# The mixing stage of a routed tree FFN with x transposed once per block, and padding copied in DRAM

### Which function is being tuned?

```python
def _L0_ffn_ref(x, w1s, b1s, w2s, b2s):      # x: layer-normed h
    flat_x = x.reshape(B * S, D)
    for _ in range(DEPTH + 1):               # 8 levels of a binary tree
        score = einsum('td,td->t', flat_x, w1s[current]) + b1s[current]
        choice = ((sign(score) + 1) / 2).astype(int32)
        current = current * 2 + choice + 1
        ...
    path_weights = gelu(abs(logits), approximate=False)
    for i in range(DEPTH + 1):
        t_i = einsum('td,tdo->to', flat_x, w2s[nodes_i]) + b2s[nodes_i]
        out = out + t_i * path_weights[:, i][:, None]
```

### What was edited?

Before the scatter GpSimd copies x next to itself, so a row of the table holds x twice and is 208 words long instead of 144. The fill rows are written once to a spare block, behind which the tree's weights are loaded; then the spare block is copied to the 32 regions from DRAM to DRAM, one contiguous piece each. Two constants are made in addition, a two-byte identity and a selection tile.

In mix_blocks TensorE transposes x once per block (twice x is 128 columns), and the rest of the row once. The 12 path weights are split into three two-byte parts (high, middle, low), for up to eight blocks in one instruction each: two activations of ScalarE and three operations of VectorE. The parts of a pair are transposed together, and 12 matmuls with the selection tile spread them, summed in PSUM, over the channels. VectorE multiplies these in PSUM by the transposed x, 768 columns at a time, and writes the operand of the mixing, which is as before. The rows have 32 places instead of 8, the output 16 instead of 8, the id copies of GpSimd are gone, and the loops are written out.

The diff, first of scan_and_route, then the new lines of mix_blocks alone:

```diff
@@ -736,21 +736,21 @@
 NODES = 255
 LEVELS = 8
 NT = TILES * 4
-ROW = 144
+ROW = 208
 UNITS = 12
 GRP = 32
 BLK = 128
 TOKENS = B * TOK
 NBLK = (TOKENS + GRP * (BLK - 1)) // BLK
 NBLK += -NBLK % 8
-X0, P0, H0, ID0 = 0, 64, 76, 140
+X0, P0, H0, ID0, K0 = 0, 128, 140, 204, 80
 KT = 7
 REG = TOKENS // BLK + 1
 SPARE = GRP * REG
 CHN, QC = TILES // 2, 8
 
 
-def scan_and_route(nc, ctx, A, h1, avg, cen, wt, gid, row0, ident, rows_d):
+def scan_and_route(nc, ctx, A, h1, avg, cen, wt, gid, row0, ident, ident_b, sel, rows_d):
 
     def sb(name, shape, dt=F32):
         return ctx.enter_context(nc.sbuf_tensor("r_" + name, shape, dt))
@@ -834,9 +834,8 @@
             sp.dma_start(dst, src).then_inc(table, 16)
             n += 16
         sp.wait_ge(consts, CONST_ALL)
-        heads = rows_d[0:SPARE * BLK, :].rearrange("(g r) c -> r g c", g=GRP)
-        sp.dma_start(heads[0:BLK - 1, :, :], fill[0:BLK - 1, :].rearrange("p (o c) -> p o c", o=1).broadcast_to([BLK - 1, GRP, ROW])).then_inc(filled, 16)
-        sp.dma_start(rows_d[SPARE * BLK:SPARE * BLK + BLK, :], fill[:, :]).then_inc(filled, 16)
+        spare = rows_d[SPARE * BLK:SPARE * BLK + BLK, :]
+        sp.dma_start(spare, fill[:, :]).then_inc(filled, 16)
         w2 = A["w2T"]
         for l in range(6):
             k, side = l // 2, l % 2
@@ -856,14 +855,18 @@
         for l in range(6):
             n0, cn = 2 ** l - 1, 2 ** l
             r = GRP // cn
-            q = P0 - 16 + l
+            q = P0 - K0 + l
             ld(wt[q:q + 1, :, 6, :].rearrange("q (v r) o -> q v r o", r=r),
                b2[n0:n0 + cn, :].rearrange("(q v r) o -> q v r o", q=1, r=1).broadcast_to([1, cn, r, C]))
         for l, per in ((6, 2), (7, 4)):
             n0, cn = 2 ** l - 1, 2 ** l
             for u in range(per):
-                q = P0 - 16 + (6 if l == 6 else 8) + u
+                q = P0 - K0 + (6 if l == 6 else 8) + u
                 ld(wt[q:q + 1, :, 6, :], b2[n0:n0 + cn, :].rearrange("(q g u) o -> q g u o", q=1, u=per)[:, :, u, :])
+        sp.wait_ge(filled, 16)
+        heads = rows_d[0:SPARE * BLK, :].rearrange("(g r) c -> g (r c)", g=GRP)
+        pads = spare[0:BLK - 1, :].rearrange("(o r) c -> o (r c)", o=1)
+        sp.dma_start(heads[:, 0:(BLK - 1) * ROW], pads.broadcast_to([GRP, (BLK - 1) * ROW])).then_inc(filled, 16)
         sp.wait_ge(table, n)
 
         sp.wait_ge(filled, 32)
@@ -896,9 +899,15 @@
         step(g.iota(fill[:, ID0:ID0 + 1].bitcast(I32), pattern=[[0, 1]], base=TOKENS, channel_multiplier=0))
         step(g.memset(wt[:, :, 6, :], 0.0))
         v = wt[:, :, 6, :]
-        step(g.affine_select(out=v, in_=v, compare_op=ALU.not_equal, fill=1.0, base=-(H0 - 16), pattern=[[0, GRP], [-1, C]], channel_multiplier=1))
+        step(g.affine_select(out=v, in_=v, compare_op=ALU.not_equal, fill=1.0, base=-(H0 - K0), pattern=[[0, GRP], [-1, C]], channel_multiplier=1))
         for q in range(2):
             g.memset(pay[:, q, :, ID0 + 1:ROW], 0.0)
+        step(g.tensor_copy(ident_b[:, :], ident[:, :]))
+        step(g.memset(sel[:, :, :], 0.0))
+        v = sel[:, :, :].rearrange("p k (e c) -> p k e c", e=2)
+        for r in range(2):
+            for part in range(3):
+                step(g.affine_select(out=v, in_=v, compare_op=ALU.not_equal, fill=1.0, base=-(C * r + UNITS * part), pattern=[[-2, KT - 1], [-1, 2], [0, C]], channel_multiplier=1))
 
         m = [0]
 
@@ -937,6 +946,8 @@
             pool.wait_ge(slots_ready, c + 1)
             pool.wait_ge(h_kept, 2 * c + 2)
             pool.wait_ge(x_kept, 2 * c + 2)
+            done(g.tensor_copy(pay[:, c % 2, :, X0 + C:X0 + 2 * C], pay[:, c % 2, :, X0:X0 + C]))
+            pool.wait_ge(weights, m[0])
             for k in range(QC):
                 g.indirect_dma_start(rows_d, bass.IndirectOffsetOnAxis(ap=slot_i[:, c % 2, k:k + 1], axis=0), pay[:, c % 2, k, :], None).then_inc(scattered[c % 2], 16)
 
...
+def mix_blocks(nc, ctx, wt, gid, row0, ident, ident_b, sel, rows_d, out_d):
+    def bank(name, shape=(P, 512), dt=F32):
+        return ctx.enter_context(nc.psum_tensor(name, list(shape), dt))
+    PAIRS = NBLK // 2
+    RING, ORING, PARTS, TURNS = 32, 16, 16, 4
+    GROUPS = [(0, 2), (2, 4), (4, 6), (6, 8), (8, 12), (12, 16)] + [(b, b + 8) for b in range(16, NBLK, 8)]
+    GROUP_OF = {b: n for n, (lo, hi) in enumerate(GROUPS) for b in range(lo, hi)}
+    rows = sb("m_rows", [P, RING, ROW])
+    rest = sb("m_rest", [P, PARTS, UNITS])
+    parts = sb("m_parts", [P, PARTS, C], BF16)
+    turns = sb("m_turns", [P, TURNS, 4, P])
+    partsT = sb("m_partsT", [P, 2, P], BF16)
+    xsT = sb("m_xsT", [P, 2, 2, KT - 1, P])
+    w_cur = sb("m_w_cur", [P, 4, KT, C])
+    orow = sb("orow", [P, ORING, C])
+    turned_bank, parts_bank = bank("turned_bank"), bank("parts_bank", (P, 1024), BF16)
+    spread_of = [bank(f"spread{h}", (P, 1024)) for h in range(2)]
+    mixed_bank, back_bank = bank("mixed_bank"), bank("back_bank")
+    zeroed, weighed, high, split, turned, turns_kept, partsT_kept, spread, scaled, w_kept, mixed, mixed_kept, back, back_kept = (sem("m_" + n) for n in
+        "zeroed weighed high split turned turns_kept partsT_kept spread scaled w_kept mixed mixed_kept back back_kept".split())
+    rows_in = [sem(f"m_rows_in{i}") for i in range(RING // 2)]
+    written = [sem(f"m_written{i}") for i in range(ORING // 2)]
+        return 0 <= m < PAIRS
+    def in_of(m):
+        return rows_in[m % (RING // 2)], 32 * (m // (RING // 2) + 1)
+    def out_of(m):
+        return written[m % (ORING // 2)], 32 * (m // (ORING // 2) + 1)
+    def weights_of(n):
+        lo, hi = GROUPS[n]
+        return rows[:, lo % RING:lo % RING + hi - lo, P0:P0 + UNITS]
+    def parts_of(n, s):
+        lo, hi = GROUPS[n]
+        return parts[:, lo % PARTS:lo % PARTS + hi - lo, UNITS * s:UNITS * s + UNITS]
+    def rest_of(n):
+        lo, hi = GROUPS[n]
+        return rest[:, lo % PARTS:lo % PARTS + hi - lo, :]
+    def groups_at(t, wide, narrow):
+        return [n for n, (lo, hi) in enumerate(GROUPS) if lo // 2 - (wide if hi - lo == 8 else narrow) == t]
+    SPLIT = {}
+    for t in range(-1, PAIRS):
+        for kind, wide in (("remainder", 3), ("middle", 2), ("low", 1)):
+            for n in groups_at(t, wide, 1):
+                SPLIT[kind, n] = len(SPLIT) + 1
+        for b in range(NBLK):
+            m = b // 2
+            if b >= RING and b % 2 == 0:
+                sp.wait_ge(*out_of(m - RING // 2))
+            r = sp.value_load(row0[0:1, b:b + 1], min_val=0, max_val=SPARE * BLK)
+            sp.dma_start(rows[:, b % RING, :], rows_d[bass.ds(r, BLK), :]).then_inc(in_of(m)[0], 16)
+        def remainder(n):
+            v.wait_ge(weighed, n + 1)
+            v.wait_ge(high, n + 1)
+            d.tensor_tensor(rest_of(n), weights_of(n), parts_of(n, 0), ALU.subtract).then_inc(split, 1)
+        def middle(n):
+            v.wait_ge(split, SPLIT["remainder", n])
+            d.tensor_copy(parts_of(n, 1), rest_of(n)).then_inc(split, 1)
+        def low(n):
+            v.wait_ge(split, SPLIT["middle", n])
+            d.tensor_tensor(parts_of(n, 2), rest_of(n), parts_of(n, 1), ALU.subtract).then_inc(split, 1)
+        def keep_parts(m):
+            v.wait_ge(turned, 2 * m + 2)
+            if m > 1:
+                v.wait_ge(spread, 2 * (m - 1))
+            d.tensor_copy(partsT[:, m % 2, :], parts_bank[:, 0:P]).then_inc(partsT_kept, 1)
+        def scale(m):
+            v.wait_ge(turns_kept, m + 1)
+            if m > 1:
+                v.wait_ge(mixed, m - 1)
+                x = turns[:, m % TURNS, h:h + 1, :].broadcast_to([P, KT - 1, P])
+                v.wait_ge(spread, 2 * m + h + 1)
+                d.tensor_tensor(xsT[:, m % 2, h, :, :], spread_of[h][:, 0:(KT - 1) * P].rearrange("p (k n) -> p k n", k=KT - 1), x, ALU.mult).then_inc(scaled, 1)
+        def keep_mixed(m):
+            v.wait_ge(mixed, m + 1)
+            if m > 1:
+                v.wait_ge(back, m - 1)
+            d.tensor_copy(oT[:, m % 2, :], mixed_bank[:, 0:P]).then_inc(mixed_kept, 1)
+        for t in range(-1, PAIRS + 2):
+            if there(t):
+                keep_parts(t)
+            if there(t - 1):
+                scale(t - 1)
+            if there(t - 2):
+                keep_mixed(t - 2)
+            for n in groups_at(t, 3, 1):
+                remainder(n)
+            for n in groups_at(t, 2, 1):
+                middle(n)
+            for n in groups_at(t, 1, 1):
+                low(n)
+        def weigh(n):
+            lo, hi = GROUPS[n]
+            for m in range(lo // 2, hi // 2):
+                act.wait_ge(*in_of(m))
+            if lo >= PARTS:
+                act.wait_ge(turned, lo - PARTS + hi - lo)
+            a.activation(parts_of(n, 0), weights_of(n), ACT.Gelu).then_inc(high, 1)
+            act.wait_ge(high, n + 1)
+            a.activation(weights_of(n), weights_of(n), ACT.Gelu).then_inc(weighed, 1)
+        def keep_turns(m):
+            act.wait_ge(turned, 2 * m + 2)
+            if m >= TURNS:
```

(156 more changed lines are left out.)

### Where does the old version spend its time?

How to read it: one execution, slowest core, us unless ns; L and a number is a source line. 1 busy time by engine, 2 the same in 40 slices (tenths; PEclk the granted TensorE clock), 3 DMA queues, 4 the chain that set the end, 5 groups by cost and what they waited for, 6 DMA issues and landing times. The chain is left out here.

```text
span 757.0 us, 17120 instructions
## 1 busy us (share of the span) xinstructions
PE 635.5 (84%) x5322; PEld 331.7 (44%) x5322; DVE 563.7 (74%) x1090; ACT 451.5 (60%) x916; POOL 488.2 (64%) x541
## 2 busy tenths in 40 slices
PE   1699999999999999963799978873079999999990
PEld 1122222222222222211466655542068788887870
DVE  1279888888888888872489979887177787878770
ACT  1487777777777777610587677753056665656560
POOL 5756888888888887456205654557427676767763
PEclk9999999999999999965899999998579999999995
DMA  8033333323333330000001111167822212111100
GB/s 328 14 113 112 112 112 112 113 112 113 112 113 112 112 112 1 2 0 20 23 20 38 57 48 46 49 151 157 143 58 57 55 50 53 54 47 51 54 14 0
DMA packets 53040, 57.71 MB, mean 76 GB/s; under 512 B 31951, under 2 KB 48829, under 8 KB 50931
## 3 DMA queue, kind: packets, MB, share of 16 engines
q1 hardware_dynamic: 47395, 49.98, 21.7%
q0 software_dynamic: 5120, 6.84, 3.1%
q10 hardware_dynamic: 464, 0.13, 0.1%
HBM read 47.68 MB, written 10.28 MB: 77 GB/s over the span
## 5 line engine op out<-in xcount | busy, mean ns | idle before, releaser
L1707 POOL DMA_INDIRECT out<-orow,ids x96 | 100.0, 1042 | 58.9 <-DMA out<-orow,ids 35.2
L629 PE MATMUL b_v<-x_px,w_kv 64*64 64x512 f32 x256 | 133.7, 606 | 0.0
L630 PE MATMUL b_v<-x_px,w_kv 64*64 64x512 f32 x256 | 133.7, 606 | 0.0
L631 PE MATMUL b_k<-x_px,w_kv 64*64 64x512 f32 x256 | 133.7, 606 | 0.0
L628 PE MATMUL b_k<-x_px,w_kv 64*64 64x512 f32 x256 | 133.6, 606 | 0.0
L1597 DVE TENSOR_TENSOR m_xs<-m_rows 128x768 f32<-128x768 f32 x96 | 91.3, 952 | 28.6 <-ACT m_rows L1627 27.7
L399 POOL TENSOR_TENSOR pre<-va 128x1024 f32<-128x1024 f32 x32 | 76.2, 2380 | 42.4 <-DVE va L485 42.4
L378 POOL TENSOR_TENSOR half_px<-x_px 128x1024 f32<-128x1024 f32 x32 | 75.8, 2369 | 34.2 <-DMA x_px<-in_x 28.9
L941 POOL DMA_INDIRECT rows_by_group<-r_pay,r_slot_i x64 | 69.9, 1091 | 42.0 <-DVE r_slot_i L1292 24.3
L485 DVE TENSOR_TENSOR va<-b_a,v_sb 128x512 f32<-128x512 f32 x128 | 84.9, 685 | 14.1 <-PE b_a L646 14.0
L471 DVE TENSOR_TENSOR qk<-b_k,q 128x512 f32<-128x512 f32 x128 | 86.7, 679 | 8.3 <-PE b_k L631 7.0
(11 more groups left out here) (235 smaller groups left out, 1620.1 us busy)
## 6 DMA issues: line engine op xcount, KB each, us to landing
x_px<-in_x SPq DMA_DIRECT2D x16, 2048.0 KB, 8.0
m_rows<-rows_by_group SPq DMA_DIRECT2D x96, 72.0 KB, 1.2
wt<-in_w2T SPq DMA_DIRECT2D x8, 512.0 KB
rows_by_group<-r_fill SPq DMA_DIRECT2D x1, 2286.0 KB
out<-orow,ids POOLq DMA_INDIRECT x96, 2.2
rows_by_group<-r_pay,r_slot_i POOLq DMA_INDIRECT x64
wt<-in_w2T SPq DMA_DIRECT2D x2, 256.0 KB
wt<-in_w2T SPq DMA_DIRECT2D x4, 128.0 KB
```

Source lines behind the costliest of these rows:

```text
L629: mm(b_v[i][HI, :], w_kv[LO, 1, LO], px(t, j, LO), start=True, stop=True)
L630: mm(b_v[i][LO, :], w_kv[HI, 1, HI], px(t, j, HI), start=True, stop=True)
L631: mm(b_k[i][HI, :], w_kv[HI, 0, HI], px(t, j, HI), start=True, stop=True).then_inc(done["kv_product"], 1)
L1707: nc.gpsimd.indirect_dma_start(out_d, bass.IndirectOffsetOnAxis(ap=ids[:, b % (2 * ROWS):b % (2 * ROWS) + 1], axis=0), orow[:, b % ROWS, : ...
```

### How long did it take before?

| what | value |
|---|---|
| median of 3 runs | 757.93 us |
| the profiled execution's own time | 758.81 us |
| its span | 757.0 us |
| busy TensorE, VectorE, ScalarE, GpSimd | 84%, 74%, 60%, 64% |
| mean rate of DMA | 76 GB/s |
| DMA packets under 512 B, of all | 31951 of 53040 |
| rows read by the mixing stage | 96 DMAs of 72.0 KB |

### Did it help?

New time over old: 1.0326, so slower.

The kernel after the change takes 783.02 us (median of 9 runs, 780.53 to 786.32) against 758.4 us before (10 runs): the ratio is 1.0326, with a 95% interval of 1.0305 to 1.0348. It is slower by 3.3%.

The account below looks back on a forecast made before the run. The prediction took TensorE to set the pace of steady mixing. From 757.9 us it took 27 for mixing and 3 for the hand-over, added 2 for the first chain and took 3 at the end: 727 us, range 711 to 748 us.

Parts of the forecast that it names:

- The sum of TensorE's work: Steady mixing: TensorE's work per pair falls to 3.25 us with overlap, 0.59 us less for 46 pairs, 27 us gained.
- the output ring doubles: Steady mixing: ScalarE's 2.38 us wait, taken for earlier output writes with room for four pairs, goes with the doubled room.
- TensorE bounds the old mixing: Steady mixing before the change: TensorE is busy 97% at full clock and takes 3.84 us a pair.
- the hand-over: Passage into mixing: without the fill at the load queue's head the scatters decide, 2 us later; 3 us less.
- longer first chain: Start of mixing: split, spread and multiply lengthen the first chain, costing 2 us.
- The end: After mixing: a shorter backlog ahead of the last output issue at 746.5 us gives back 3 us.
- The rival named for the slower side: Hand-over: padding copied in DRAM takes 190 us, holding it until 608 us; kernel ends near 787 us; slower overall 10%.

### Why was the prediction wrong?

The main cause: TensorE's completion signals are held back while GpSimd issues the indirect DMAs of the output, by up to 2.7 us, and in the new order of the work these delays come back to TensorE as waits. With the output written by plain DMAs of SyncE the kernel after the change took 719.45 us instead of 783.02 us; with the plain writes kept and the indirect DMAs put back beside them, their data going to spare tensors that no one waits for, it took 790.83 us on a chip on which the kernel before takes 767.74 us, 1.0279 of it. With copies on GpSimd in their place it took 724.96 us there.

- The sum of TensorE's work was about right. The prediction put a pair of blocks at 3.25 us from the durations of its matmuls and transposes, and took TensorE to set the pace, so that steady mixing would be 27 us shorter. An undisturbed pair of the kernel after takes 2.98 us, and 3.20 us is the mean where the signals are on time. With the issues in place a pair takes 4.36 us, and mixing is 24.7 us longer.
- The step that failed is how it read a wait, and that it took the wait to go: "ScalarE also waits 2.38 us for something that the trace can't name ...; I take it for the earlier output writes, whose tile has only four pairs of room", and "the output ring doubles, so that wait goes". The wait was for TensorE's own signal, held back by the issue: the transpose that ScalarE needed ended at 639.93 us and signalled at 641.63 us, while the earlier writes of its places had landed by 631.5 us. The profile before has the landing of such a write at 2.2 us (median), which four pairs of 3.84 us cover many times over. With plain writes and the same eight places, the kernel before fell from 757.26 to 725.72 us. The change doubled the room and kept all 96 issues, and so kept the cause.
- That TensorE bounds the old mixing was only half right. It showed 97% busy and 3.84 us a pair; its own work is 3.46 us, the pair without the issues. Of the 0.38 us between, the profile shows 0.13 us as idle time of TensorE. The rest counts as busy: the record of a transpose lasts 0.28 us, while the next one can start 0.11 us behind it, so a wait of up to about 0.17 us leaves no gap between the records. The hold itself lies between a matmul's end and its signal, which no record of TensorE shows. The Trainium skill says on the page "Perfetto Trace Analysis", in the section "Summary: the profiler window per engine type", that TensorE's end in the profile is an estimate, and that the propagation of the semaphore is hidden. This trace agrees: transposes that ended by 648.72 us signalled at 650.52 us.
- What the prediction didn't price is how the new order takes a late signal. With plain writes the old kernel fell from 757.26 to 725.72 us and the new one from 783.02 to 719.45 us. Between the first mixing and the end of the last the issues cost the old order 17.3 us and the new one 50.2 us; behind the last mixing, where GpSimd has to finish, they cost 14.7 and 10.7 us. The old kernel has two PSUM banks for the mixed tile, for the turned-back tile and for each block's transposes; the new one has one bank of each kind and spreads a pair only when the last multiply has left the banks. In the trace TensorE waits 20.2 us for the copy of the mixed tile and 12.8 us for the low parts; with plain writes the first is 0.5 us in 125 us. That the waits come from late signals is shown by the run with plain writes; that two banks would have hidden them is argued from the order of the work and was not tried.
- Idle time also took clock: the granted clock is 0.93 in mixing against 1.00 before and 1.00 with plain writes. 0.93 means that some 25 of 180 us ran at the lower level, 1.2 GHz, and a pair's twelve spreads take 0.82 us there instead of 0.51 us. By the level that is at most 13 us of work.
- The first mixing was forecast 1 us earlier (3 us gained at the hand-over, 2 us lost in a longer first chain) and starts 2.95 us later: the hand-over gained 1.5 us, and the first chain, in which the first pairs split, spread and multiply one after the other, is 4.5 us longer. The end gave back 4.1 us where 3 us were forecast. These are small beside 24.7 us.
- The rival named for the slower side, a padding copy that takes 190 us, didn't occur: it is issued at 415.6 us and has landed by 428.7 us, in packets of up to 52,832 bytes where those of the fill before had 576. (Its price mixed two units: 3302 KB at the rate of 2286 KB in 129.5 us is 187 us.)
- Loops written out were not the cause: the kernel before with its loops written out took 751.93 us, 0.9916 of itself.
- Without the issues the change is worth little: 719.45 us against 725.72 us for the kernel before with the same plain writes, 6 us, and not 27 us. A pair is 0.26 us shorter (3.20 against 3.46 us), about 12 us for 48 pairs. But the first mixing starts 4 us later, and TensorE's granted clock is at 0.5 until 569.4 us, 7.5 us into mixing, where the old order has full clock from 557.2 us on.

### What carries over to other kernels?

Where an engine waits for something that the trace can't name, compare the ends of the matmuls that it needs with the semaphore's updates before the wait is explained by something else; a matmul's end in the profile is not its signal. GpSimd's indirect DMAs that run beside dense TensorE work can hold back TensorE's signals, so take them out once to see what they cost, before the work around them is rebuilt. An order with one PSUM bank per step seems to need its signals on time (argued here, not tried with two banks); price it with the latest signal in the trace, not with the sum of the durations.

### What did the runs show of the hardware?

An update of a TensorE semaphore that falls due within about 1.6 us after the start of an indirect DMA's issue on GpSimd (0.98 us long) often comes only 0.3 to 1.3 us after the issue's end (median 0.6 us), about when the DMA's first packet starts, or, with a second issue right behind it, after the end of that one (24 of the late ones): in the mixing of the kernel after 99 of 145 were late by over 0.3 us, at most 2.7 us, and several then come within 0.1 us. Updates that fall due while the packets run are on time (0 of 10 late, and 0 of 16 in the run that put the DMAs back). Copies on GpSimd of about the same length (0.88 us) do nothing of the kind (0 of 250), nor do plain DMAs of SyncE (0 of 251). VectorE's multiply of 768 columns takes 952 ns with the issues and without them, so it isn't slowed itself. The page "SBUF — State Buffer" of the Trainium skill says in "Who interferes with whom" that TensorE never waits on anyone, which it says of the SBUF's ports; here TensorE's signals did wait. By what path the issue holds them back, and why it holds so few in the scan stage (4 of 66 in the kernel after, 16 of 62 in the kernel before), these runs don't show.
